# First attention computed with scores in both orientations, state sums in 64x64 blocks, and no repeated replication

## The diff under test

The first attention computes the scores twice. The first time, by rows of queries, only for the maximum of each query; those maxima are turned into a row and enter the second product as a further channel (`TOP_ROW`), against a row of ones. The second time the scores come out with the keys on partitions, in 2 blocks of 512 queries times 8 tiles of keys, and the exponential goes straight into the weights for the values. A column of ones beside the values gives the sums; their reciprocals are spread over 96 partitions by a product with ones. In the scan stage all sums over states are made in 64x64 blocks, no replication is made twice, two tables of steps (`BACK_AT`, `POOL_C`) are changed, the product that puts the image into its bank stands one step earlier, and eight matmuls (`keep_warm`) stand at its end.

```diff
...
 DVE_TILES = 2
 WARM_GROUP = [{7: 2, **{g: 3 for g in range(8, 14)}}, {0: 8, 1: 4, **{g: 2 for g in range(4, 8)}}]
 WOVEN = [True, False]
-WARM_L1 = [0, 4, 0]
+TOP_ROW, PT_RING = 32, 3
 TILE_COUNT = TURNS * TILES
 STEPS = TILE_COUNT * NS
 LAG = 2
...
 CONV_AT = {at + k: (n, taps) for n, at in enumerate([11, 14, 17, 20, 23, 26]) for k, taps in enumerate([(0, 1), (2,), (3,)])}
 CV_AT = {at + (LAG if n else 1): n for at, (n, taps) in CONV_AT.items() if taps[-1] == TAPS - 1}
 BC_AT = {31 + TILES * h + j: (h, j) for h in range(2) for j in range(TILES)}
-FEAT_AT, BACK_AT = {58 + 2 * n: n for n in range(KT // 2)}, {g: kt for kt, g in enumerate([69, 70, 71, 72, 80, 82, 84, 85])}
+FEAT_AT, BACK_AT = {58 + 2 * n: n for n in range(KT // 2)}, {g: kt for kt, g in enumerate([69, 70, 71, 72, 79, 80, 81, 82])}
 PRE_AT = {82 + 4 * h + k: (h, k) for h in range(2) for k in range(4)}
 OUT_AT = {49 + 2 * n + q: (n, q) for n in range(4) for q in range(2)}
 SILU_AT = {15: "z0", 30: "x1", 64: "z1"}
...
 HALVES = [(g, h) for g in range(STEPS) if g not in AHEAD for h in range(2)]
 FIRST = {g: q for q, (g, h) in enumerate(HALVES) if h == 0}
 SPLITS = [g for g in FIRST if FIRST[g] % DA_RING == DA_RING - 1]
-POOL_C = [34, 37, 45, 58, 61, 80, 87, 90, 93, 94]
+POOL_C = [34, 37, 49, 58, 61, 83, 87, 90, 93, 94]
 DEFER = [c for c in POOL_C if c % NS < NS - 1 and c + 2 < STEPS]
 STORE_AT = 44
 SIDE = {*Z_AT, *DT_AT, *CENTER_AT, *SPREAD_AT, *CONV_AT, *BC_AT, *PRE_AT, *OUT_AT, *range(4, STEPS, NS)}
...
                     return
                 if g:
                     pe.wait_ge(hC_done, dve_products(g))
-                twice = g - 1 in POOL_C and g not in SIDE and g < STEPS - 1
-                for _ in range(2 if twice else 1):
-                    for i in range(2):
-                        for h in range(2):
-                            mm = one_hot(s, slice(LO * h, LO * h + LO), i, h, t, half(crep, h))
+                for i in range(2):
+                    for h in range(2):
+                        mm = one_hot(s, slice(LO * h, LO * h + LO), i, h, t, half(crep, h))
                 mm.then_inc(crep_mm, 1)
 
             def total(g):
...
                     pe.wait_ge(hC_pool, POOL_C.index(g) + 1)
                 else:
                     pe.wait_ge(hC_done, dve_products(g + 1))
-                wide = s < NS - 1 and g + 1 not in SIDE and g not in DEFER and g - 1 not in DEFER
                 for b in range(2):
                     for h in range(2):
-                        own = slice(LO * b, LO * b + LO)
-                        rows = slice(0, P) if wide else own
+                        rows, own = slice(LO * b, LO * b + LO), slice(LO * b, LO * b + LO)
                         mm = pe.matmul(half(acc, b)[LO * h:LO * h + LO], ident[rows, own], half(hst[rows, g % H_RING, :], h),
                                        start=s == 0, stop=s == NS - 1)
                 mm.then_inc(sum_mm, 1)
...
                 replicate(g)
                 if g == 0:
                     project_z(2)
+                if g == STEPS - 1:
+                    pe.wait_ge(scan_done, STEPS - 1)
+                    pe.wait_ge(pre_done, 1)
+                    pe.matmul(img_ps[0][0:C], ident[0:C, 0:C], img, start=True, stop=False)
                 if g - 2 in DEFER:
                     total(g - 2)
                 if g and g - 1 not in POOL_C:
...
                 beside(g)
                 if g - 1 in POOL_C and g - 1 not in DEFER:
                     total(g - 1)
-            pe.wait_ge(scan_done, STEPS - 1)
-            pe.wait_ge(pre_done, 1)
-            pe.matmul(img_ps[0][0:C], ident[0:C, 0:C], img, start=True, stop=False)
             total(STEPS - 1)
             def last_tile(m, k):
 
...
             pe.wait_ge(near_mm, 4)
             last_tile(1, 0)
             last_tile(1, 1)
+            keep_warm(8, half(crep, 0))
 
         @block.scalar
         def _(act):
...
         pT_bank, v_bank = ps_t[:, 0:HALF], ps_t[:, HALF:L]
         yb_bank = [ps_s[:, 1, 0:HALF], ps_s[:, 1, HALF:L]]
 
+        def half_t(n):
+            return ps_t[:, bass.ts(n % 2, HALF)]
+
         def unit_bank(layer, n):
             return yb_bank[n % 2] if WOVEN[layer] and n >= 4 else [ps_u, ps_v, pT_bank, v_bank][n % 4]
 
...
                     mm = pe.matmul(ps_t[:, n * HALF + q * C:n * HALF + (q + 1) * C], xnr[:, bass.ts(4 * n + q, P)],
                                    wv[:, :], start=True, stop=True)
                 mm.then_inc(v_mm, 1)
-            keep_warm(WARM_L1[0], ps_v)
             pe.wait_ge(q_done, 1)
             pe.wait_ge(k_done, 1)
+            pe.wait_ge(ones_set, 5)
+            sums = [ps_u, ps_v]
 
             def scores(t):
                 if t >= 2:
-                    pe.wait_ge(p_done, t - 1)
+                    pe.wait_ge(nmx_done, t - 1)
                 for h in range(2):
-                    rows = slice(HP * h, HP * (h + 1))
-                    mm = pe.matmul(ps_s[:, t % 2, bass.ts(h, HALF)], q1[rows, bass.ts(t, P)], k1[rows, bass.ts(h, HALF)],
-                                   start=True, stop=True)
+                    mm = pe.matmul(ps_s[:, t % 2, bass.ts(h, HALF)], q1[:, bass.ts(t, P)], k1[:, bass.ts(h, HALF)], start=True, stop=True)
                 mm.then_inc(s_mm, 1)
 
-            def turn_weights(t):
-                pe.wait_ge(p_done, t + 1)
-                if t:
-                    pe.wait_ge(pT_done, t)
-                else:
+            def tops(b):
+                pe.wait_ge(nmx_done, 4 * (b + 1))
+                if b:
+                    pe.wait_ge(top_done, 1)
+                for t in range(4):
+                    mm = pe.matmul(ps_v[0:1, bass.ts(t, P)], nmx1[:, 4 * b + t:4 * b + t + 1], ident[:, :], start=True, stop=True)
+                mm.then_inc(top_mm, 1)
+
+            def turned_scores(n):
+                b, m = divmod(n, KT)
+                if n == 0:
                     pe.wait_ge(v_done, 2)
-                for m in range(KT):
-                    mm = pe.transpose(ps_t[:, bass.ts(m, P)], p1[:, t % 2, bass.ts(m, P)], ident[:, :])
-                mm.then_inc(pT_mm, 1)
-
-            def weighted(t):
-                pe.wait_ge(pT_done, t + 1)
-                if t:
-                    pe.wait_ge(o_done, t)
-                for m in range(KT):
-                    mm = pe.matmul(ps_u[:, 0:C], pT1[:, t % 2, m, :], v1[:, m, :], start=m == 0, stop=m == KT - 1)
-                mm.then_inc(o_mm, 1)
-
-            def turn_out(t):
-                pe.wait_ge(o_done, t + 1)
-                if t:
-                    pe.wait_ge(x2_done, t)
-                pe.transpose(ps_v[0:C, 0:P], o1[:, t % 2, :], ident[:, :]).then_inc(oT_mm, 1)
-
-            scores(0)
-            for t in range(KT):
-                if t + 1 < KT:
-                    scores(t + 1)
-                if t < 2:
-                    keep_warm(WARM_L1[1 + t], ps_v)
-                turn_weights(t)
-                if t:
-                    weighted(t - 1)
-                if t >= 2:
-                    turn_out(t - 2)
-            weighted(KT - 1)
-            turn_out(KT - 2)
-            turn_out(KT - 1)
+                if m == 0:
+                    pe.wait_ge(top_done, b + 1)
+                if n >= 2:
+                    pe.wait_ge(pT_done, n - 1)
+                pe.matmul(half_t(n), k1[:, bass.ts(m, P)], q1[:, bass.ts(b, HALF)], start=True, stop=True).then_inc(st_mm, 1)
+
+            def weighted(n):
+                b, m = divmod(n, KT)
+                pe.wait_ge(pT_done, n + 1)
+                if n == KT:
+                    pe.wait_ge(top_done, 2)
+                pe.matmul(sums[b][0:C + 1], v1[:, m, :], pT1[:, n % PT_RING, :], start=m == 0, stop=m == KT - 1).then_inc(pv1_mm, 1)
+
+            def spread_recs(b):
+                pe.wait_ge(rec_done, b + 1)
+                pe.wait_ge(nmx_done, KT)
+                pe.matmul(ps_s[0:C, b, 0:HALF], ones1[:, :], rec1[:, b, :], start=True, stop=True).then_inc(rec_mm, 1)
+
+            for t in range(6):
+                scores(t)
+            tops(0)
+            scores(6)
+            turned_scores(0)
+            turned_scores(1)
+            scores(7)
+            for n in range(2 * KT):
+                weighted(n)
+                if n + 2 < 2 * KT:
+                    turned_scores(n + 2)
+                if n == 3:
+                    tops(1)
+                if n == KT + 1:
+                    spread_recs(0)
+            spread_recs(1)
 
             pe.wait_ge(qkv_w_in, 16)
             for layer, plan in enumerate(LAYER_PLANS):
...
 
         @block.gpsimd
         def _(pool):
+            pool.memset(q1[HP:2 * HP, :], 0.0).then_inc(ones_set, 1)
+            pool.wait_ge(ones_set, 1)
+            pool.memset(k1[HP:2 * HP, :], 0.0).then_inc(ones_set, 1)
+            pool.wait_ge(ones_set, 2)
+            pool.memset(k1[TOP_ROW:TOP_ROW + 1, :], 1.0).then_inc(ones_set, 1)
+            pool.wait_ge(ones_set, 3)
```

(118 more changed lines are left out.)

## The computation

```python
# x: (4, 96, 32, 32); _gn normalizes groups of 3 channels
def _L1_conv_ref(x, Wq, Wk, Wv):                  # the first attention
    xf = x.reshape(n, c, h * w)                   # 96 channels, 1024 positions
    q = jnp.einsum('oc,ncl->nol', Wq, xf)         # 24 channels
    k = jnp.einsum('oc,ncl->nol', Wk, xf)
    v = jnp.einsum('oc,ncl->nol', Wv, xf)         # 96 channels
    scores = jnp.einsum('nol,nom->nlm', q, k)     # 1024 x 1024
    mask = jax.nn.softmax(scores, axis=-1)
    feat = jnp.einsum('ncm,nlm->ncl', v, mask)
    return feat.reshape(n, c, h, w)
# L0: four mamba branches; each has 192 channels, 16 states and a scan over 1024 positions
    def step(s, inp):
        s = s * dA + (dtt * xt)[:, :, None] * bt[:, None, :]
        return (s, jnp.einsum('bds,bs->bd', s, ct))
x = x + _L0_conv_ref(_gn(x), ...)   # scan stage
x = x + _L1_conv_ref(_gn(x), ...)   # first attention
x = x + _L2_conv_ref(_gn(x), ...)   # neighbourhood attention
x = x + _L3_conv_ref(_gn(x), ...)   # neighbourhood attention
```

## Baseline

| what | value |
|---|---|
| time, median of 3 | 548.72 us |
| the profiled execution | 549.52 us |
| span of its slowest core (core 1) | 547.7 us |
| spans of the cores | 541.8 to 547.7 us |
| granted TensorE clock, mean of a core | 0.967 to 0.977 |
| busy: PE, DVE, ACT, POOL | 88%, 77%, 54%, 62% |
| first scores start, chain of waits | 406.01 us |
| last statistics of the attention's result end | 442.78 us |

### Its profile

The page is one execution under the profiler, slowest core; times in us unless marked ns, Lnnn a source line. Parts: engine busy times, 40 slices in busy tenths (PEclk is TensorE's granted clock), DMA queues, the critical chain, the costliest instruction groups (busy, mean ns, idle before and its releaser), DMA issues. The chain is left out here.

```text
span 547.7 us, 8781 instructions; the slowest of 8 cores (541.8 to 547.7 us)
## 1 busy us (share of the span) xinstructions
PE 481.5 (88%) x3322; PEld 220.4 (40%) x3322; DVE 423.0 (77%) x424; ACT 296.2 (54%) x561; POOL 339.0 (62%) x223
## 2 busy tenths in 40 slices
PE   6988798989988887999978886998599999998996
PEld 4342222222222221355212221242267777886784
DVE  2576999999999999959999999799634347543561
ACT  1587786685475563725696434243335518762373
POOL 5451999869958999979959999998110043000400
PEclk9999899999999999869999999799979999999998
DMA  6605997855697895786856568793060000000000
GB/s 154 164 3 110 221 154 143 183 135 140 148 206 158 190 205 164 186 175 177 202 127 155 143 159 209 179 247 82 1 241 1 1 2 2 2 1 1 2 3 14
DMA packets 22186, 65.59 MB, mean 120 GB/s; under 512 B 5072, under 2 KB 7184, under 8 KB 21888
## 3 DMA queue, kind: packets, MB, share of 16 engines
q1 hardware_dynamic: 21120, 63.38, 50.2%
q0 software_dynamic: 768, 1.57, 1.5%
q10 hardware_dynamic: 256, 0.08, 0.1%
HBM read 63.51 MB, written 1.51 MB: 119 GB/s over the span
## 5 line engine op out<-in xcount | busy, mean ns | idle before, releaser
L1059 POOL TENSOR_TENSOR m_dBx<-m_dtx,m_brep 128x1024 f32<-128x1024 f32 x95 | 222.2, 2363 | 38.5 <-DVE m_hst L1198 20.3
L823 ACT ACTIVATE m_dA<-m_dt,m_aneg 128x512 f32<-128x512 f32 x180 | 119.2, 684 | 125.3 <-DVE m_hst L1202 89.7
L1202 DVE TENSOR_TENSOR_SCAN m_hst<-m_dA,m_dBx 128x1024 f32<-128x1024 f32 x60 | 136.9, 2281 | 3.0 <-ACT m_dA L823 1.9
L506 PE MATMUL m_crep<-m_bcs,m_pickf 64*64 64x512 f32 x712 | 99.9, 635 | 35.5 <-DVE m_hst L1178 34.6
L564 PE MATMUL m_acc<-m_hst,ident 64*64 64x512 f32 (+1 forms) x768 | 124.9, 620 | 4.1 <-DVE m_hst L1178 2.5
L1178 DVE TENSOR_TENSOR m_hst<-m_hst,m_crep 128x1024 f32<-128x1024 f32 x86 | 103.1, 1199 | 9.8 <-PE m_crep L506 9.5
L1744 POOL COPY t_xw<-t_xnp 97x100 f32<-97x100 f32 (+2 forms) x66 | 15.9, 297 | 100.7 <-DVE t_xnp L1870 100.7
L564 PEld LDWEIGHTS m_acc<-m_hst,ident 64*64 64x64 f32 (+1 forms) x768 | 33.7, 139 | 83.4 <-issue 70.1
L506 PEld LDWEIGHTS m_crep<-m_bcs,m_pickf 64*64 64x64 f32 x712 | 19.4, 133 | 101.4 <-DVE m_hst L1178 82.0
L1209 DVE TENSOR_TENSOR_SCAN m_hst<-m_dA,m_hst,m_dBx 128x512 f32<-128x512 f32 x30 | 38.5, 1283 | 1.1
L1205 DVE TENSOR_TENSOR_SCAN m_hst<-m_dA,m_dBx 128x512 f32<-128x512 f32 x30 | 36.5, 1215 | 1.2 <-POOL m_dBx L1059 1.2
(11 more groups left out here) (266 smaller groups left out, 699.9 us busy)
## 6 DMA issues: line engine op xcount, KB each, us to landing
m_brep<-bc SPq DMA_DIRECT2D x190, 256.0 KB
m_crow<-bc SPq DMA_DIRECT2D x20, 256.0 KB, 5.9
t_table<-in_table SPq DMA_DIRECT2D x1, 1526.0 KB, 9.2
t_table<-in_table SPq DMA_DIRECT2D x1, 1045.5 KB, 11.5
feat<-m_fe SPq DMA_DIRECT2D x4, 192.0 KB, 4.0
m_hst<-in_w_in SPq DMA_DIRECT2D x1, 672.0 KB
m_cw<-in_convw SPq DMA_DIRECT2D x1, 672.0 KB, 8.6
m_wout<-in_wout SPq DMA_DIRECT2D x1, 576.0 KB, 9.7
```

The lines of the kernel that those rows point to most:

```text
L506: return pe.matmul(dst[LO * i:LO * i + LO], pickf[rows, at, i:i + 1].broadcast_to([LO, LO]), half(bcs[rows, t, :], h), start=True, stop=True)
L823: nc.scalar.activation(dA_half(q), half(dt[:, i % DT_RING, :], h), ACT.Exp, scale=aneg[:, t, j, s:s + 1]).then_inc(dA_done, 1)
L1059: pool.tensor_tensor(dBx[:, g % B_RING, :], dtx[:, i % DTX_RING, :], brep[:, g % R_RING, :], ALU.mult).then_inc(dBx_done, 1)
L1202: dve.tensor_tensor_scan(out, dA[:, a:a + L], inp, 0.0, ALU.mult, ALU.add).then_inc(scan_done, 1)
```

## Measured

New time over old: 1.0306, so slower.

| | before | after |
|---|---|---|
| median of 10 runs | 549.35 us (547.88 to 550.61) | 566.36 us (563.92 to 574.25) |
| ratio after / before | | 1.0306, 95% interval 1.0277 to 1.0336 |
| profiled execution | 549.52 us | 573.4 us |
| spans of its cores | 541.8 to 547.7 us | 556.6 to 562.5, one 571.6 us |

The account below looks back on a forecast made before the run. TensorE was taken to bound the first attention, VectorE the scan stage except where the clock falls. 548.7 + 12 (attention) - 1 (eight matmuls) + 1 (scan stage) = 561 us, range 553 to 569.

Parts of the forecast that it names:

- TensorE's work in the attention: First attention: 96 instructions at 0.44 us, 42 us, plus about 2.5 for small products: 44.5 us against 31.6, 13 more.
- the end: End of the first attention: four exposed vector operations, of the same order as the old exposed start; 12 booked for 13.
- The eight matmuls ahead of the attention: Ahead of the first attention: they keep TensorE awake and give back about 1 us.
- The scan stage: Scan stage: VectorE limits except where the clock falls; cheaper sums gain nothing there, +1 us in the mean.
- Filler and clock: Scan stage: 184 full-height sums, called filler, go to half the price and leave TensorE idler, with the same falls or more.
- the same falls or one more: Scan stage: falls of the granted clock stay or grow by one, each some 4 to 6 us, shortened by less backlog.

## Review

### Why the time went up by 17 us, and where the prediction held

**The outcome.** The change has two parts that go opposite ways. With the new first attention alone, on the old scan stage, the kernel took 569.4 us, 1.041 of the kernel before; with the changed scan stage alone, ahead of the old attention, it took 543.2 us, 0.990. Together they are 1.031. The main cause of the slowdown is that the new attention gives TensorE, which already was its limit, more to do: from the first scores to the last weighted sum its chain takes 49.9 us, where the eight old turns of scores, turned weights and weighted sums took some 31.6 (3.95 us each). From the statistics ahead of the attention to those behind it that makes 64.0 us instead of 45.3.

**The forecast of 561 us, 553 to 569, slower.** Direction and range held, but the sum came out near by luck, through two errors of opposite sign: the attention was booked at 11 us more and brought 18.7, the scan stage at 1 us more and brought about 4 less.

**TensorE's work in the attention: held.** The forecast counted 96 instructions of 512 columns at 0.44 us plus 2.5 us of small products, 44.5 us. With queries and keys padded with zeros to 128 rows, which takes away the switches described next, first scores to last weighted sum took 44.8 us (394.52 to 439.35). A product of two instructions is 0.86 us in that run, but for those behind the small products. Leaving out half of the pass for the maxima took 6.5 us off the stage, so the whole pass, the price of computing scores twice, is some 13 us; that is an estimate, twice the half.

**A term that was missing: the switches of height, about 5 us.** The forecast had nothing for them. In the loop a product over 64 rows (turned scores) and one over 128 rows (weighted sums) alternate, and each takes 1.03 to 1.05 us. With zeros up to 128 rows, in the same order and with the same waits in the loop, each takes 0.86 us, the loop from the first weighted sum to the last is 28.2 us instead of 33.1, and the kernel 1.0215 of the kernel before instead of 1.0306, 5 us less. So the rows of zeros cost nothing and saved 0.17 to 0.19 us a product. TensorE's wait for the exponentials, the other candidate, is left as it was by the zeros and so is not the cause. The weight loads show where the time goes: where the height stays, the next load starts 0.43 us after the last, under a running matmul; at a change of height it starts only with the product it belongs to. The page "TensorEngine Tiling (Array Packing)" of the Trainium skill, section "Key Properties", says that a change of the tiling mode drains TensorE; if the step from 64 to 128 rows is such a change, the traces agree.

**A term that was mis-sized: the end, 2.7 us.** The forecast took the exposed start of the old pipeline and the four vector operations at the new one's end to be of the same order, and booked 1 us off for them. From the last weighted sum to the statistics behind the attention 6.9 us passed (446.74 to 453.68). One of the four is a reciprocal of 512 values that lie in one partition: 3.37 us, 2.7 more than the 0.68 us of a multiplication of 96x512. The old kernel's reciprocals took 0.15 us for 128 values, one in each partition. The page "VectorE: DVE Perf Modes" of the Trainium skill, in "First, the fixed hardware budget", describes reciprocal as a divide that is repeated 8 times in the pipe; the trace has it at 6.6 ns a value, five times the multiplication. No run took it away; its place on the chain is read from the trace. Some 0.5 us more lies in the normalization ahead (1.30 us for 0.81), which now runs beside five fills on GpSimd; that they cause it was not tried.

**The eight matmuls ahead of the attention: held.** They were booked at 1 us. The old attention took 44.85 us behind the new tables without them and 43.63 us behind the whole changed scan stage, 1.2 us less; with the new attention it is 0.7 us, 64.0 against 64.7 behind the old scan stage. Ahead of the old attention, the clock between 380 and 400 us is 1.00 with them on seven of eight cores (0.83 to 0.91 without).

**The scan stage: the step that failed.** The forecast judged only the filler that goes (full-height sums, replications made twice), and said the falls of the clock would stay or grow. Taking only the filler out gave 0.998, with an interval of 0.995 to 1.000. It passed over the tables of steps as if they were neutral, and they are what moved the stage: with only them, and the image's product one step earlier, the kernel took 543.9 us, 0.993, while the filler stayed in.

The old tables had GpSimd make the product at step 80, the first state of a tile. TensorE then stood 3.98 us in one piece, on all eight cores. On core 1 the clock was 0.66 between 340 and 350 us, the replication behind the gap ran at 1.2 GHz (1.98 us where the same eight instructions take 1.09), and VectorE waited 2.6 us for its next replication; on the eight cores it was busy 16.1 to 17.5 of 20 us between 340 and 360 us. The clock is not all of that loss: a second wait of 0.7 us for a replication, 8 us later, comes at a clock of 1.00. With that product at step 83 and another moved from 45 to 49, the longest wait is 1.6 us, the clock stays at 1.00 from 320 to 360 us and VectorE is busy 19.5 of 20 us on all eight cores.

The page "TensorE: Matmul & The Clock Gate" of the Trainium skill, section "What's actually happening", has the clock set by how busy the array has recently been; these two traces agree, since the clock fell where TensorE waited 6.1 us between 325 and 362 us, 4.0 of them in one piece, and stayed where it waited 4.5. That the length of a gap decides is not shown. On core 2 of the changed kernel TensorE waited 10.0 us in six waits, the longest 2.5 us, and the clock was 0.63 from 340 to 360 us; on core 3 of the kernel with the changed scan stage alone, whose scan stage is the same, it waited 10.0 us in six waits, the longest 2.5 us, and the clock stayed at 1.00. The fall at 230 us had no such gap ahead of it either (longest wait 1.9 us between 200 and 232 us). It cost core 1, the slowest of the kernel before, more than the one at 340 us: VectorE waited 6.2 us for replications between 215 and 262 us, 3.4 between 335 and 362. It was deep on two cores there and on one core of the changed kernel; its cause stays open. Among the tables, the two moved products, the returns of the features and the earlier image product were not tried apart.

**Filler and clock: partly held.** With the filler gone and the new tables, the clock between 320 and 340 us is 0.81 to 0.98 on five cores and VectorE loses about 1 us more between 340 and 360 us than with the filler kept. So the filler did serve the clock there, but in the time its loss costs about what it gives back. What the median hides is the late cores: in 8 of 25 executions of kernels with the whole changed scan stage one or two cores ended more than 8 us behind the median core, in none of 46 with the old scan stage, with only the filler gone, or with only the tables new. On the one late core of the changed kernel whose trace was read the clock was 0.63 between 340 and 360 us and VectorE busy only 15.2 of 20 us. To that extent the forecast of the same falls or one more came true; why these cores are late stays open.

### What to carry over

When products of different height alternate on TensorE, try padding them to the same height: the rows of zeros cost nothing here, and each switch cost 0.18 us. Before counting on a transposed layout, look where the small vectors end up: a reciprocal of 512 values in a single partition took as long as four products of 0.86 us. And where the clock falls, look at where TensorE waits ahead of the fall, and not only at its filler: the new tables of steps gave 0.7% here, taking the filler out nothing that was shown.

### What the runs showed of the hardware that was not expected

- Between a 64-row and a 128-row product of 512 columns the weight load is not hidden: 1.03 to 1.05 us a product instead of 0.86. A 128-row product behind one that loads a single column (128x1) or a single row (1x96) takes 1.03 us too.
- A reciprocal of 1x512 float32 takes 3.37 us on VectorE, 0.68 us a multiplication of 96x512.
- TensorE at 5.8 of 10 us busy from 300 to 330 us of the changed kernel kept a clock of 1.00, with these waits on core 1 (us in total, times, longest us):

```profile
PE m_crep L506 <- DVE m_hst L1176: 13.3, 9, 1.9
```

- The same work of TensorE met two different clocks. Core 2 of the changed kernel and core 3 of the kernel with the changed scan stage alone run the same scan stage; TensorE is busy alike from 320 to 340 us and has the same waits from 325 to 362 us, yet one falls to 0.63 and the other stays at 1.00 (busy time of PE, PEld, DVE, ACT, POOL, then PEclk, DMA share, GB/s; core 2 first, then core 3):

```profile
320.00:340.00 20.00, 10.85 (x92) 2.86 (x88) 19.69 (x14) 7.53 (x12) 19.32 (x11) 1.00 0.71 160
340.00:360.00 20.00, 17.48 (x68) 6.16 (x68) 15.22 (x11) 5.85 (x9) 18.58 (x9) 0.63 0.93 213
...
320.00:340.00 20.00, 10.87 (x92) 2.86 (x88) 19.71 (x14) 7.45 (x12) 19.31 (x11) 1.00 0.68 168
340.00:360.00 20.00, 17.40 (x122) 6.54 (x119) 19.52 (x15) 8.47 (x13) 19.98 (x10) 1.00 0.86 222
```

  So a fall of the clock read from one core of one execution needs the other cores beside it before a cause is named.
